# Query rows turned by VectorE and DRAM for 29 of 32 pairs, and scalings of keys and probabilities on ScalarE

## What was changed

For pairs 3 to 31 (29 of 32) the query rows are no longer transposed by TensorE. VectorE transposes 32x32 blocks of them, a store to and a load from DRAM put the blocks in place, ScalarE makes the high part and GpSimd the low part. Queries of a pair are projected two blocks sooner (`pair_ahead`), and the query buffers hold one pair in place of two. ScalarE, in place of VectorE, scales the keys and, in the blocks whose probabilities go through DRAM, the probabilities. Both halves of a block's probabilities are turned and stored one after the other in all blocks. The next group's query weights are loaded and split earlier.

```diff
+QUERY_TURNED = 3
...
-        q_hi = put("q_hi", [P, 2, R, 2 * P], F32R)
-        q_lo = put("q_lo", [P, 2, R, 2 * P], F32R)
+        q_hi = put("q_hi", [P, 2, R, P], F32R)
+        q_lo = put("q_lo", [P, 2, R, P], F32R)
+        q_blocks = put("q_blocks", [P, 2, R * P])
+        q_back = put("q_back", [P, 2, R * P])
...
+        def pair_ahead(n):
+
+            pair = n // 2 + (2 if n % 2 == 1 else 1)
+            return pair if QUERY_TURNED <= pair < PAIRS * G and n >= 2 * QUERY_TURNED - 3 else None
...
                 send(0)
-                if n % 2 == 0:
-                    send(1)
+                send(1)
                 fetch(0)
-                if n % 2 == 1:
-                    send(1)
                 fetch(1)
...
+            def move_queries(pair, i):
+
+                j = pair - QUERY_TURNED
+                sp.wait_ge(q_blocks_ready, query_index(pair, i) + 1)
+                if j:
+                    sp.wait_ge(q_fetched[i], 16 * j)
+                sp.dma_start(q_dram[i].rearrange("(p x) -> p x", p=P), q_blocks[:, i, :]).then_inc(q_sent[i], 16)
+                sp.wait_ge(q_sent[i], 16 * (j + 1))
+                if j:
+                    sp.wait_ge(q_back_lo_ready, query_index(pair - 1, i) + 1)
+                sp.dma_start(q_back[:, i, :].rearrange("p (i x) -> p i x", i=4),
+                             q_dram[i].rearrange("(i m x) -> m i x", i=4, x=P)).then_inc(q_fetched[i], 16)
...
+                if n % 2 == 0 and pair_ahead(n):
+                    move_queries(pair_ahead(n), 1)
                 if by_dma(n):
                     move_blocks(n)
+                if n % 2 == 1 and pair_ahead(n):
+                    move_queries(pair_ahead(n), 0)
...
+            def queries_low(pair, i):
+
+                pool.wait_ge(q_hi_ready, 2 * pair + i + 1)
+                pool.tensor_tensor(query_cols(q_lo, i), query_rows(i), query_cols(q_hi, i).bitcast(F32), ALU.subtract)\
+                    .then_inc(q_back_lo_ready, 1)
...
+                    if b % 2 == 0 and pair_ahead(n):
+                        pool.wait_ge(exp_done, 4 * n)
+                        q_root(next_pair, next_pair % 2)
+                        queries_low(next_pair, 0)
                     if b % 2 == 0 and before_end(g, b, 2) and n > 0:
                         k_root(next_pair)
-                    if b % 2 == 1 and before_end(g, b, 1):
+                    if n in (1, 3):
                         q_root(next_pair, next_pair % 2)
+                    if n >= 5 and b % 2 == 1 and before_end(g, b, 1):
+                        queries_low(next_pair, 1)
                     if b == 1 and n > 1:
                         wo_low(g)
+                    if b == 3 and before_end(g, b, 5):
+                        wq_low(g + 1)
...
+            def queries_high(pair, i):
+
+                act.wait_ge(q_fetched[i], 16 * (pair - QUERY_TURNED + 1))
+                act.wait_ge(scores_done, 2 * (2 * (pair - 1) + i) + 2)
+                act.activation(query_cols(q_hi, i), query_rows(i), ACT.Copy).then_inc(q_hi_ready, 1)
+
+            def k_scale(pair):
+
+                act.wait_ge(k_rstd_ready, pair + 1)
+                for i in range(4):
+                    act.activation(k_rows[:, i, :], k_rows[:, i, :], ACT.Copy, scale=k_rstd[:, i:i + 1])\
+                       .then_inc(k_scaled, 1)
...
+            def scale_probs(n):
+                act.wait_ge(inv_ready, n + 1)
+                for h in range(R):
+                    act.activation(probs[:, h, :], probs[:, h, :], ACT.Copy, scale=row_inv[:, h:h + 1])\
+                       .then_inc(probs_ready, 1)
...
+                    if queries_ahead and n > 1:
+                        k_scale(next_pair)
                     if b % 2 == 0 and n >= 1 and by_dma(n - 1):
                         back_high(n - 1, range(0, 1))
                     exps(n, b)
+                    if b == 5 and before_end(g, b, 3):
+                        wkv_high(g + 1)
                     if n == 1:
                         q_copy(next_pair)
                     if n in (1, 2):
                         o_high(n - 1, (b - 1) % 2)
-                    if queries_ahead and n > 1:
+                    ahead = pair_ahead(n) if b % 2 == 1 else None
+                    if n == 3:
                         q_copy(next_pair, range(0, 1))
+                    elif ahead:
+                        q_copy(ahead, range(0, 1))
+                    if by_dma(n):
+                        scale_probs(n)
                     if n >= 1 and by_dma(n - 1):
                         back_high(n - 1, range(1, 2) if b % 2 == 0 else range(2))
+                    if b % 2 == 0 and pair_ahead(n):
+                        queries_high(next_pair, 0)
                     if keys_ahead:
                         for half in range(2):
                             if n == 0:
                                 kv_high(next_pair, half, par)
                             else:
                                 k_copy(next_pair, half)
-                    if queries_ahead:
-                        if n > 1:
-                            q_copy(next_pair, range(1, 2))
-                            k_high(next_pair, par)
+                    if n == 1:
                         q_high(next_pair, par)
+                    if n == 3:
+                        q_copy(next_pair, range(1, 2))
+                        k_high(next_pair, par)
+                        q_high(next_pair, par)
+                        q_copy(ahead)
+                    if n >= 5 and queries_ahead:
+                        if ahead:
+                            q_copy(ahead, range(1, 2))
+                        k_high(next_pair, par)
+                        queries_high(next_pair, 1)
                     if b == 1 and n > 1:
                         wo_high(g)
-                    if b == 5 and before_end(g, b, 3):
+                    if b == 3 and before_end(g, b, 5):
                         wq_high(g + 1)
...
+            def turn_queries(pair, i):
+
+                dve.wait_ge(q_copied, pair * 2 + (i + 1))
+                if pair > QUERY_TURNED:
+                    dve.wait_ge(q_sent[i], 16 * (pair - QUERY_TURNED))
+                dve.transpose(q_blocks[:, i, :].rearrange("p (j h b) -> p j h b", j=4, h=R),
+                              q_rows[:, i, :].rearrange("p (h a j) -> p j h a", h=R, j=4)).then_inc(q_blocks_ready, 1)
...
                 dve.reciprocal(row_inv[:, :], row_sum[:, :]).then_inc(inv_ready, 1)
+                if by_dma(n):
+                    return
...
+                    ahead = pair_ahead(n)
+                    if b % 2 == 0:
+                        dve.wait_ge(q_rstd_ready, g * PAIRS + (b // 2 + 1))
+                        if ahead:
+                            q_norm(ahead, range(1, 2))
                     maxima(n)
                     if n == 2:
                         pt_low(n - 1)
-                    if b % 2 == 0:
-                        dve.wait_ge(q_rstd_ready, g * PAIRS + (b // 2 + 1))
                     bias_of(n, b)
+                    if b % 2 == 0 and ahead:
+                        q_add(ahead)
+                        turn_queries(ahead, 1)
                     queries_ahead = b % 2 == 1 and before_end(g, b, 1)
-                    if queries_ahead:
-                        k_scale(next_pair)
                     if n >= TURNED_FIRST + 2:
                         o_low(n - 2, n % 2)
                     if n >= 3:
...
                         o_low(n - 1, (b - 1) % 2)
                     normalise(n)
                     if by_dma(n):
-                        turn_blocks(n, range(0, 1) if queries_ahead else range(2))
-                    if queries_ahead:
+                        turn_blocks(n)
+                    if n == 3:
                         q_norm(next_pair, range(0, 1))
                         k_low(next_pair, par)
                         q_norm(next_pair, range(1, 2))
                         for half in range(2):
                             q_low(next_pair, half, par)
-                        if by_dma(n):
-                            turn_blocks(n, range(1, 2))
+                    if b % 2 == 1 and ahead:
+                        q_norm(ahead, range(0, 1))
+                    if n >= 5 and queries_ahead:
+                        k_low(next_pair, par)
+                    if b % 2 == 1 and ahead:
+                        turn_queries(ahead, 0)
...
-                pe.wait_ge(q_lo_ready, pair * 2 + (half + 1))
+                if pair < QUERY_TURNED:
+                    pe.wait_ge(q_lo_ready, pair * 2 + (half + 1))
+                else:
+                    pe.wait_ge(q_back_lo_ready, query_index(pair, b % 2) + 1)
                 pe.wait_ge(k_lo_ready, pair + 1)
                 if after_start(g, b, 1):
                     pe.wait_ge(exp_done, n * 4 - 2 + 2 * half)
                 i = b % 2
                 for h in (2 * half, 2 * half + 1):
```

(114 more changed lines are left out.)

## What the kernel has to compute

```python
kv = concatenate([context, latents], axis=1)          # 256 tokens a batch
q, k, v = latents @ Wq, kv @ Wk, kv @ Wv              # 32, 8 and 8 heads of 128
q, k = rms_norm(q, q_norm_w), rms_norm(k, k_norm_w)
scores = einsum('bhgqd,bhkd->bhgqk', qg, k) / sqrt(128)
probs = softmax(scores)
out = einsum('bhgqk,bhkd->bhgqd', probs, v) @ Wo
x = x + tanh(g_xattn[0]) * out
```

## The kernel as it stood

| | us | instructions |
|---|---|---|
| time, median of 3 runs | 1140.09 | |
| time of the profiled execution | 1140.05 | |
| its span | 1138.3 | 19589 |
| TensorE matmuls busy | 1121.9 (99%) | 6507 |
| VectorE busy | 934.1 (82%) | 2402 |
| ScalarE busy | 586.2 (51%) | 1352 |
| GpSimd busy | 479.9 (42%) | 415 |
| query transposes L2040, TensorE | 33.4 | 256, of 273 ns |
| probability scaling L1409, VectorE | 144.6 | 256, of 628 ns |
| block transposes L1395, VectorE | 127.3 | 118, of 1098 ns |

### Its profile

One profiled execution on the slowest core, in us unless ns is written; L12 is line 12 of the kernel. 1 busy time (PEld: TensorE's weight loads), 2 busy tenths in 40 slices (PEclk: granted clock), 3 DMA queues, 4 the chain that ended last, 5 costly groups with the idle time before them and its releaser, 6 DMA issues.

```text
span 1138.3 us, 19589 instructions
## 1 busy us (share of the span) xinstructions
PE 1121.9 (99%) x6507; PEld 958.3 (84%) x6507; DVE 934.1 (82%) x2402; ACT 586.2 (51%) x1352; POOL 479.9 (42%) x415
## 2 busy tenths in 40 slices
PE   8999999999999999999999999999999999999998
PEld 7888888888888888888888888887888878687786
DVE  7889898989988889898898988999787768784355
ACT  5646556455555555645565564654444445434432
POOL 4535354443544535355353554433333303234542
PEclk9999999999999999999999999999999999999999
DMA  7032333334333243333423333221222212763216
GB/s 268 2 129 94 121 121 117 100 120 128 103 120 120 94 147 104 111 103 122 145 95 112 122 112 113 92 86 46 62 83 84 72 61 85 294 253 110 89 44 259
DMA packets 122664, 132.11 MB, mean 116 GB/s; under 512 B 10418, under 2 KB 87218, under 8 KB 122310
## 3 DMA queue, kind: packets, MB, share of 16 engines
q1 hardware_dynamic: 117078, 118.53, 31.5%
q0 software_dynamic: 3760, 8.40, 2.3%
q10 hardware_dynamic: 1728, 3.93, 0.9%
HBM read 91.50 MB, written 43.25 MB: 118 GB/s over the span
## 4 chain that ended last, share of the span: by engine, by line
PE 81%; DVE 12%; POOL 3%; issue 2%; ACT 1%; DMA 0%; DVEq 0%
PE bank L424 22%; PE bank L426 21%; PE bank L425 21%; PE bank L2440 5%; PE bank L2289 3%; PE bank L2452 2%; DVE probs L1409 2%; PE bank L2040 2%; DVE k_junk L1354 2%; POOL wkv_lo L704 2%; DVE row_max L1372 1%; POOL q_rstd L726 1%; PE bank L2008 1%; PE bank L2088 1%; DVE x_sb L1414 1%
## 5 line engine op out<-in xcount | busy, mean ns | idle before, releaser
L759 POOL TENSOR_TENSOR pt_lo<-p_back,pt_hi 128x512 fp32r<-128x512 f32 x118 | 158.3, 1354 | 234.1 <-ACT pt_hi L976 234.0
L987 ACT ACTIVATE probs<-bank,exp_bias,q_rstd 128x256 f32<-128x256 f32 x256 | 141.0, 561 | 77.5 <-DVE exp_bias L1380 77.4
L424 PE MATMUL bank<-wkv_hi,kv_src_lo 128*128 128x256 f32 x512 | 146.5, 286 | 3.7 <-POOL wkv_lo L704 3.5
L1409 DVE TENSOR_SCALAR probs<-probs,row_inv 128x256 f32<-128x256 f32 x256 | 144.6, 628 | 2.3
L425 PE MATMUL bank<-wkv_lo,kv_src_hi 128*128 128x256 f32 x512 | 145.0, 283 | 0.0
L426 PE MATMUL bank<-wkv_hi,kv_src_hi 128*128 128x256 f32 x512 | 144.9, 283 | 0.0
L1395 DVE STREAM_TRANSPOSE p_blocks<-probs 128x512 f32<-128x512 f32 x118 | 127.3, 1098 | 2.0
L1372 DVE TENSOR_REDUCE row_max<-bank 128x2 f32<-128x512 f32 x128 | 86.0, 684 | 35.0 <-PE bank L426 33.9
L980 ACT ACTIVATE o_hi<-bank 128x512 fp32r<-128x512 f32 x64 | 38.2, 596 | 146.6 <-PE bank L426 146.0
L424 PE MATMUL bank<-wo_hi,o_lo 128*128 128x512 f32 x256 | 106.6, 416 | 1.2 <-DVE o_lo L1401 1.2
L424 PEld LDWEIGHTS bank<-wkv_hi,kv_src_lo 128*128 128x128 f32 x512 | 98.2, 192 | 6.8 <-POOL wkv_lo L704 6.3
(11 more groups left out here) (303 smaller groups left out, 2995.1 us busy)
## 6 DMA issues: line engine op xcount, KB each, us to landing
p_dram<-p_blocks SPq DMA_DIRECT2D x118, 256.0 KB, 2.0
p_back<-p_dram SPq DMA_DIRECT2D x118, 256.0 KB, 2.8
weights<-r_w SPq DMA_DIRECT2D x16, 768.0 KB, 10.0
wq_raw<-wq SPq DMA_DIRECT2D x28, 256.0 KB, 3.9
wo_raw<-wo SPq DMA_DIRECT2D x28, 256.0 KB, 3.6
wkv_raw<-wkv SPq DMA_DIRECT2D x14, 256.0 KB, 4.1
gu_raw<-w_gate SPq DMA_DIRECT2D x10, 256.0 KB, 3.4
gu_raw<-w_up SPq DMA_DIRECT2D x10, 256.0 KB, 3.9
```

Of the source, the lines that this page charges most:

```text
L424: eng.matmul(out_ap, a_lo, b_hi, start=start, stop=False)
L759: pool.tensor_tensor(pt_cols(pt_lo, c), back_rows(c), pt_cols(pt_hi, c).bitcast(F32), ALU.subtract)\
L987: act.activation(probs[:, h, :], scores_ps[h // 2][:, (h % 2) * 256:(h % 2) * 256 + 256], ACT.Exp, bias=exp_bias[:, h:h + 1], scale=q_rstd ...
L1409: dve.tensor_scalar(probs[:, h, :], probs[:, h, :], row_inv[:, h:h + 1], None, ALU.mult)\
```

## Measured

Change in run time: +9.5%.

The changed kernel takes 1249.12 us (median of 4 runs, 1243.68 to 1253.84) against 1140.1 us for the kernel before on the same chip: 1.0952 times as long, with an interval of 1.0907 to 1.0998. It is 109 us slower. The changed kernel's own runs lie further apart than those of before.

The account below looks back on a forecast made before the run. TensorE was taken to bound the attention stage, busy 258.51 of 260 us. From 1140.1 us, minus 25.2 for transposes and plus 3 for delayed probabilities, it forecast 1118 us, 8 times in 10 between 1111 and 1132.

Parts of the forecast that it names:

- Eight transposes a pair are worth 0.87 us, 25.2 us in all: On TensorE in attention: dropping eight query transposes saves 0.87 us a pair, 25.2 us over 29 pairs.
- The query turn, its store and its load are off the path: Blocked query turn and its DRAM transfers cost no time, because queries are projected a pair sooner.
- VectorE is relieved: VectorE loses probability scaling (2.17 us for four heads), key scaling and queries' low parts, and gains only two block transposes.
- The scalings on ScalarE delay the returned probabilities by little, 0.1 us a pair, 3 us in all: In odd blocks scaling stands ahead of ScalarE's copy of returned probabilities; charged 0.1 us a pair, 3 us in all.
- The 1.6 us estimated for a block's scalings: ScalarE's added scaling work, estimated at 0.4 us a head, 1.6 us a block, shrinking a slack of 1.9 us.
- The 0.5 us by which the exponentials were to begin sooner: VectorE, less loaded, begins the maxima and with them the exponentials some 0.5 us sooner, against 0.6 us missing per pair.
- The other side: exponentials, scaling, copy and low part in series, 1152 us: Series on ScalarE and GpSimd: weighing waits 1.3 us a pair, 38 us against 25 saved, 1152 us; slower given 0.12.

## Looking back

### Why the prediction missed

The forecast was 1118 us with a range of 1111 to 1132; the kernel took 1249.12 us against 1140.1, 109 us slower instead of 22 faster.

**The main cause** is that VectorE's sums of squares of the queries, which read both operands from SBUF, were moved to where GpSimd subtracts, and are held up by it: their median went from 285 to 884 ns, with the same instruction 256 times. Four of the eight in a pair stand ahead of the keys' low part, so TensorE waited 2.5 us a pair for the scores, and then ran at the lower clock for some us. Reading one of the two operands from PSUM, with nothing else changed but two waits that guard the bank, took the kernel from 1249.1 to 1155.8 us. No run took GpSimd's subtractions away; that it is GpSimd that holds the sums up is read from the trace, where they take 0.28 us without it and 1.26 us beside it. The second cause is the scalings on ScalarE. The four kernels, all with the queries turned by VectorE and DRAM:

| us | scalings on ScalarE | scalings on VectorE |
|---|---|---|
| sums of squares, both operands in SBUF | 1249.1 | 1207.6 |
| sums of squares, one operand in PSUM | 1155.8 | 1115.8 |

Before is 1140.1. From there: -24.3 (to 1115.8) for the turning of the queries off TensorE and the rest of the change, +40.0 for the scalings on ScalarE, +93.3 for the held-up sums, together +109.0. The other way round the table the parts are 91.8 and 41.5 us, so they add up with hardly any interplay.

The Trainium skill, "SBUF — State Buffer", section "Who interferes with whom", states that a VectorE instruction with two SBUF inputs contends with a GpSimd instruction that reads SBUF, and one with at most one SBUF input, outside the two-port modes (faster modes that use both of VectorE's ports to SBUF), does not. The runs agree: 1.26 against 0.28 us with both operands in SBUF, and 0.28 us with one in PSUM under the same cover. In one place they differ, and the measurement decides: the sums of squares of the keys have both operands in SBUF and stood beside a GpSimd power of 128x8 that reads SBUF, and all 72 of them took 0.28 us.

Step by step:

- *Eight transposes a pair are worth 0.87 us, 25.2 us in all.* Right for the pair: with one operand of the sums from PSUM and the scalings back on VectorE, a pair took 22.93 instead of 23.80 us. That this kernel as a whole took 24.3 us less than before, so near to 25.2, is partly luck, as two things outside the sum cancel. Before, TensorE waited in one even block of seven groups for the low part of the next group's key and value weights, which GpSimd makes, and the block took 12.39 instead of 11.39 us; the wait is gone, 7 us. And one query projection moved from block 61 to block 3: block 3 took 17.89 instead of 12.41 us, while block 61 still took 11.91 instead of 12.41 us, since TensorE waited 4.15 us there for VectorE's low part of the values.
- *The query turn, its store and its load are off the path.* Right where nothing else is late: in that kernel TensorE was busy 259.37 of 260 us with all of this traffic present.
- *VectorE is relieved.* This is the step that failed. It counted instructions by their durations before and left out which engine runs beside them. VectorE's busy time did fall (934.1 to 911.0 us), but the sums of squares, which were not even in the sum because their number stays the same, grew by 0.5 us each on average, eight in a pair, and four of these lie ahead of the keys' low part, for which TensorE waits.
- *The scalings on ScalarE delay the returned probabilities by little, 0.1 us a pair, 3 us in all.* This step failed too, as the second cause: the wait that it names is there, but it cost 40 us and not 3. The 1.6 us estimated for a block's scalings was good (1.71 us measured). The 0.5 us by which the exponentials were to begin sooner did not come. With the sums cured alone, they began in odd blocks 3.4 us after the block's first score matmul, against 2.55 before, because ScalarE first scales the keys (1.28 us for four), to which the sum gave no price. So the copy of the returned probabilities began 2.45 us later than before, and not 1.1 (1.6 less 0.5). On VectorE, the scalings had run at the same time as ScalarE's copy; and with them on ScalarE, VectorE waits for ScalarE (81.1 us in 500) and hands its blocks to the transfers later. Exchanging scaling and copy only moved TensorE's wait from the returned probabilities to the queries' low part (1154.2 against 1155.8 us).
- *The other side: exponentials, scaling, copy and low part in series, 1152 us.* This line is real, and with the sums of squares cured alone the kernel took 1155.8 us, about that; TensorE's wait for the returned probabilities was 1.1 us a pair there, against the 1.3 us that the prediction named without working them out. It accounts for 40 of the 133 us between 1115.8 and 1249.1, not for the main loss.
- The clock was in no step. The granted clock was 1.00 before and 0.94 from 340 to 600 us after. In the changed kernel, behind a pause of 3.05 us, 256-column matmuls started every 0.21 us, and every 0.12 us again 5.9 us after the first of them: the lower and the higher of TensorE's two levels, 1.2 and 2.4 GHz. In 200 to 700 us a block took 13.85 us against 11.47 in the kernel with both causes cured (half of 22.93); 36 blocks make 86 us, of which TensorE stood idle for 55. Most of the other 31 us went with the lower clock, as a reading of the timeline; no run separated it.

One piece of the trace had the cause ready without any run. Of four odd blocks in a group three have a subtraction of weights on GpSimd (L756, L750, L743) beside the sums of squares, the fourth has none. From 371.52 us on they took 15.74, 14.84 and 16.34 us, and the fourth 12.70 us; TensorE's pause ahead of the scores was about 3.05 us in the first three and 0.91 us in the fourth.

### What to carry to other kernels

Before moving an instruction of VectorE to another place in its list, look at what GpSimd does there: an instruction with two operands in SBUF beside a GpSimd subtraction cost about a whole GpSimd instruction here, even one of four columns, and one operand in PSUM avoided it. When work goes to a less busy engine, ask what it ran beside before: two steps that shared the time on two engines become a row on one, and the busy shares (57% for ScalarE here) don't show it. When a saving on the limiting engine is sure, as 0.87 us a pair was here, the range still has to cover every list on which a moved instruction now stands ahead of something that this engine waits for.

### What the runs showed of the hardware

- Held up by GpSimd's subtractions (1.3 us each): sums of squares 128x128, 0.28 to 1.26 us; the exponentials' bias, 128x4, both operands in SBUF, 0.16 to 1.09 us on average with the sums cured. Not held up under the same cover: the keys' low part with one operand in PSUM (0.74 us free and covered), the maxima from PSUM (0.7 us), the block transposes (1.1 us). The block transposes that the change added were thus harmless.
- GpSimd's own subtractions of probabilities were not slower for it: 1301 ns on average after, 1354 before.
- Not every GpSimd instruction holds VectorE up. The keys' sums of squares stood beside GpSimd's power of 128x8 (1.6 us long) in the changed kernel and took 0.28 us, all 72 of them in 200 to 700 us.
- VectorE's scaling of probabilities, with one operand in SBUF and a scalar for each partition, is slowed too: before, in 200 to 700 us, 0.35 us for 256 columns with GpSimd idle (64 of them), and 1.37 us (37 of them) where GpSimd's work covered it for over 95% of its time. The change took this slowing away from VectorE and put the sums of squares in its place.
